# Pair sums of a three-layer interaction network: four 96-row matmuls with operands gathered by DMA through DRAM, in place of three 128-row ones

### What is the reference?

```python
def _cin_layer(X0, Xi, W, b):
    H = W.shape[0]                       # 128
    Wr = W.reshape(H, F0_, Fi)
    return jnp.einsum('hjk,bjd,bkd->bhd', Wr, X0, Xi) + b[None, :, None]
X0 = embedded_features                   # (1024, 39, 16)
Xi, res = X0, []
for W, b in Ws:
    Xi = _cin_layer(X0, Xi, W, b)
    res.append(Xi.sum(axis=2))
return jnp.concatenate(res, axis=1)      # (1024, 384)
```

### What was edited?

The 128 rows of a tile are cut in four quarters of 32 (two batch rows each). For a quarter, x2's high part is stacked twice and its low part once on 96 partitions (`stack`), against x's high, low and high part (`diag`), so that one matmul of 96 rows and 2 x 40 columns does what a quarter's share of the three did. As partitions change, both operands go through DRAM: x2's parts are written to `x2_parts` and read back by three DMAs a tile, x's parts to `xn_parts` and read back by six DMAs a step. The pair sum of tile n moves to before chunk 9 of tile n+2, its copy out to chunk 0 of tile n+3, and `layer2` four chunks later. The last two tiles keep the old form. x is loaded in three pieces, one in each of three tiles, with a semaphore for each.

```diff
-PAIR_AT, SAVE_AT, SPLIT_AT, XN_AT = 4, 6, 6, 4
-R_FROM, R_CHUNKS = CHUNKS + 8, 6
+PAIR_AT, SAVE_AT, SPLIT_AT, XN_AT = 9, 0, 6, 4
+R_FROM, R_CHUNKS = 2 * CHUNKS + 2, 6
+QUARTERS = 4
+QUARTER = P // QUARTERS
+QUARTER_B = TILE_B // QUARTERS
+STACK = 3
+STACKED = NTILES - 2
...
-        diag_h = [sb(f"diag_h{p}", [P, TILES, TILE_B, JX], F32R) for p in range(2)]
-        diag_l = [sb(f"diag_l{p}", [P, TILES, TILE_B, JX], F32R) for p in range(2)]
+        diag = [sb(f"diag{p}", [P, QUARTER_B, QUARTERS, TILES, JX], F32R) for p in range(2)]
+        diag_h = sb("diag_h", [P, NTILES - STACKED, TILE_B, JX], F32R)
+        diag_l = sb("diag_l", [P, NTILES - STACKED, TILE_B, JX], F32R)
+        stack = [sb(f"stack{p}", [P, QUARTERS, HID], F32R) for p in range(2)]
...
+            def put_xn(g):
+                sp.wait_ge(s_xnl, g + 1)
+                if g > 0:
+                    sp.wait_ge(s_diag[(g - 1) % 2], DIAG_LOADS * ((g - 1) // 2 + 1))
+                for part, rows in enumerate((xn_h, xn_l)):
+                    sp.dma_start(xn_parts[part], rows[:, :, :].bitcast(F32)).then_inc(s_xn_parts, 16)
+
             def place_diag(g):
-                sp.wait_ge(s_xnl, g + 1)
-                for diag, parts in ((diag_h, xn_h), (diag_l, xn_l)):
-                    for b in range(TILE_B):
+                sp.wait_ge(s_xn_parts, 32 * (g + 1))
+                if g > 1:
+                    sp.wait_ge(s_pair, TILES * (g - 1))
+                for over, part in enumerate((0, 1, 0)):
+                    for b in range(QUARTER_B):
+                        row = over * QUARTER + b * EMB
+                        quarters = xn_parts[part].rearrange("(q b d) t j -> b d q t j", b=QUARTER_B, d=EMB)
+                        sp.dma_start(diag[g % 2][row:row + EMB, b, :, :, :].bitcast(F32),
+                                     quarters[b]).then_inc(s_diag[g % 2], 16)
...
+            def put_x2(tile):
+                par = tile % 2
+                sp.wait_ge(s_x2h, tile + 1)
+                if tile >= 2:
+                    sp.wait_ge(s_stack[par], STACK_LOADS * (tile // 2))
+                sp.dma_start(x2_parts[par, 0], x2_h[par][:, :].bitcast(F32)).then_inc(s_x2_parts[par], 16)
+                sp.wait_ge(s_x2l, tile + 1)
+                sp.dma_start(x2_parts[par, 1], x2_l[par][:, :].bitcast(F32)).then_inc(s_x2_parts[par], 16)
+
+            def place_stack(tile):
+                par = tile % 2
+                sp.wait_ge(s_x2_parts[par], 32 * (tile // 2 + 1))
+                if tile >= 2:
+                    sp.wait_ge(s_pair, tile - 1)
+                for over, part in enumerate((0, 0, 1)):
+                    sp.dma_start(stack[par][over * QUARTER:(over + 1) * QUARTER, :, :].bitcast(F32),
+                                 x2_parts[par, part].rearrange("(q r) h -> r q h", r=QUARTER)
+                                 ).then_inc(s_stack[par], 16)
...
+            for tile in range(STACKED):
+                g, t = (tile + 1) // TILES, (tile + 1) % TILES
+                put_x2(tile)
+                place_stack(tile)
+                if g > 0 and g + 2 < NSTEPS and t < 3:
+                    if t == 0:
+                        sp.wait_ge(s_out0, g + 1)
+                    load_x(g + 2, SLOTS[t], SLOTS[t + 1], s_x[g % 2][t])
...
             def pair_sums(tile):
-                par, t = tile // TILES % 2, tile % TILES
+                g, t = tile // TILES, tile % TILES
                 if t == 0:
-                    pe.wait_ge(s_diag[par], DIAG_LOADS * (tile // TILES // 2 + 1))
-                pe.wait_ge(s_x2l, tile + 1)
...
-                split_matmul(pair_ps[:, :, :], x2_h[tile % 2][:, :], x2_l[tile % 2][:, :],
-                             diag_h[par][:, t, :, :], diag_l[par][:, t, :, :], True, True).then_inc(s_pair, 1)
+                    pe.wait_ge(s_diag[g % 2], DIAG_LOADS * (g // 2 + 1))
+                pe.wait_ge(s_stack[tile % 2], STACK_LOADS * (tile // 2 + 1))
+                pair_free(tile)
+                rows = STACK * QUARTER
+                for q in range(QUARTERS):
+                    last = pe.matmul(pair_ps[:, q * QUARTER_B:(q + 1) * QUARTER_B, :],
+                                     stack[tile % 2][0:rows, q, :], diag[g % 2][0:rows, :, q, t, :],
+                                     start=True, stop=True)
+                last.then_inc(s_pair, 1)
...
             def round_x2(tile):
                 act.wait_ge(s_x2, tile + 1)
                 if tile >= 2:
-                    act.wait_ge(s_pair, tile - 1)
+                    act.wait_ge(s_x2_parts[tile % 2], 32 * (tile // 2))
```

More of the change, by code:

```diff
@@ L117, in dve_through, with cin_kernel @@
     return ND * tile + CJ * max(0, tile - LAST_STEP) + fields_through(tile, c)
-def cin_kernel(nc, x_all, x_row, w0a, w0b, w1, w2, b0, b1, b2, out):
+def cin_kernel(nc, x_all, x_row, w0a, w0b, w1, w2, b0, b1, b2, out, x2_parts, xn_parts):
     with ExitStack() as ctx:
@@ L184, in cin_kernel @@
         s_second = [sem(f"s_second{q}") for q in range(3)]
-        s_x = [sem(f"s_x{p}") for p in range(2)]
+        s_x = [[sem(f"s_x{p}_{q}") for q in range(3)] for p in range(2)]
         s_xn = [sem(f"s_xn{p}") for p in range(2)]
         s_diag = [sem(f"s_diag{p}") for p in range(2)]
+        s_diag_last = sem("s_diag_last")
+        s_xn_parts = sem("s_xn_parts")
+        s_x2_parts = [sem(f"s_x2_parts{p}") for p in range(2)]
+        s_stack = [sem(f"s_stack{p}") for p in range(2)]
         s_store = sem("s_store")
@@ L233, in cin_kernel @@
         CHAIN = NA + 1
-        DIAG_LOADS = 16 * 2 * TILE_B
+        DIAG_LOADS = 16 * STACK * QUARTER_B
+        STACK_LOADS = 16 * STACK
         FIRST_SLOTS = (0, 2, 5, XSLOTS)
+        SLOTS = (0, 3, 6, XSLOTS)
+        PIECE = {2: 1, 5: 2}
         LANDED = {1: 1, 2: 1, 3: 1, 4: 2, 5: 2, 6: 2}
@@ L253, in load_xn @@
                 sp.dma_start(xn[g % 2][:, :, :], x_row[g * P:g * P + P, :, :]).then_inc(s_xn[g % 2], 16)
-            def place_diag(g):
-                sp.wait_ge(s_xnl, g + 1)
-                for diag, parts in ((diag_h, xn_h), (diag_l, xn_l)):
-                    for b in range(TILE_B):
-                        rows = slice(b * EMB, (b + 1) * EMB)
-                        sp.dma_start(diag[g % 2][rows, :, b, :].bitcast(F32),
-                                     parts[rows, :, :].bitcast(F32)).then_inc(s_diag[g % 2], 16)
+            def put_xn(g):
[4 more added lines that the diff above has]
+                    sp.dma_start(xn_parts[part], rows[:, :, :].bitcast(F32)).then_inc(s_xn_parts, 16)
@@ new lines, in place_last @@
+            def place_last(bs):
+                for rows_of, parts in ((diag_h, xn_h), (diag_l, xn_l)):
+                    for b in bs:
+                        rows = slice(b * EMB, (b + 1) * EMB)
+                        sp.dma_start(rows_of[rows, :, b, :].bitcast(F32),
+                                     parts[rows, TILES - (NTILES - STACKED):TILES, :].bitcast(F32)
+                                     ).then_inc(s_diag_last, 16)
+            def put_x2(tile):
[6 more added lines that the diff above has]
+                sp.dma_start(x2_parts[par, 1], x2_l[par][:, :].bitcast(F32)).then_inc(s_x2_parts[par], 16)
@@ L275, in _ @@
             sp.wait_ge(s_warm, 1)
[L276 to L287, removed]
+            sp.wait_ge(s_out0, 1)
+            for q in range(3):
+                load_x(2, SLOTS[q], SLOTS[q + 1], s_x[0][q])
+            sp.dma_start(w2_s[:, :, :].rearrange("p j h -> p (j h)"), w2).then_inc(s_w2, 16)
+            load_xn(1)
+            put_xn(0)
+            place_diag(0)
+            for tile in range(STACKED):
[6 more added lines that the diff above has]
+                    load_x(g + 2, SLOTS[t], SLOTS[t + 1], s_x[g % 2][t])
+                if g > 0 and g + 1 < NSTEPS and t == 0:
+                    sp.wait_ge(s_dve, TILES * ND * g)
+                    sp.wait_ge(s_act, TILES * NA * g)
                     load_xn(g + 1)
[L289 to L293, removed]
+                if g + 1 < NSTEPS and t == 2:
+                    put_xn(g + 1)
+                if g + 1 < NSTEPS and t == 3:
                     place_diag(g + 1)
+                if g + 1 == NSTEPS and t in (0, 1):
+                    place_last(range(t * TILE_B // 2, (t + 1) * TILE_B // 2))
             done = BATCH - GROUP_B
@@ L338, in layer1, with pair_free @@
                              w1_h[:, js, :], w1_l[:, js, :], True, True).then_inc(s_y[bank], 1)
-            def pair_sums(tile):
-                par, t = tile // TILES % 2, tile % TILES
-                if t == 0:
-                    pe.wait_ge(s_diag[par], DIAG_LOADS * (tile // TILES // 2 + 1))
-                pe.wait_ge(s_x2l, tile + 1)
+            def pair_free(tile):
                 if tile > 0:
@@ L349, in pair_sums, with pair_sums_last @@
                     pe.wait_ge(s_out2, tile // GROUP_TILES)
+            def pair_sums(tile):
+                g, t = tile // TILES, tile % TILES
+                if t == 0:
```

(45 more changed lines are left out.)

### What does the profiler show before the change?

One profiled execution on the slowest core, in us unless ns is written; L12 is line 12 of the kernel. 1 busy time (PEld: TensorE's weight loads), 2 busy tenths in 40 slices (PEclk: granted clock), 3 DMA queues, 4 the chain that ended last, 5 costly groups with the idle time before them and its releaser, 6 DMA issues.

```text
span 1165.6 us, 21579 instructions
## 1 busy us (share of the span) xinstructions
PE 1152.4 (99%) x5478; PEld 960.2 (82%) x5478; DVE 998.9 (86%) x2987; ACT 942.5 (81%) x3135; POOL 992.7 (85%) x1067
## 2 busy tenths in 40 slices
PE   7999999999999999999999999999999999999998
PEld 4788888888888888888888888888888888888887
DVE  6899996999879897899978999799997999969985
ACT  6888886888778887788868888588985888958873
POOL 6899996999969998799978999689996999969994
DMA  9322220222211222112222212222112222112000
GB/s 338 131 88 90 91 90 5 89 88 90 91 27 70 88 89 91 65 42 79 89 88 91 65 32 88 87 91 91 55 43 85 90 91 91 26 66 90 10 22 39
DMA packets 53756, 92.44 MB, mean 79 GB/s; under 512 B 42624, under 2 KB 47104, under 8 KB 49408
## 3 DMA queue, kind: packets, MB, share of 16 engines
q1 hardware_dynamic: 53056, 90.54, 22.3%
q10 hardware_dynamic: 576, 0.53, 0.1%
HBM read 84.21 MB, written 1.57 MB: 74 GB/s over the span
## 4 chain that ended last, share of the span: by engine, by line
PE 94%; POOL 2%; SPq 1%; DMA 1%; DVE 1%; ACT 1%; issue 0%; POOLq 0%; DVEq 0%; ACTq 0%
PE y L312 24%; PE y L310 24%; PE y L311 24%; PE third L361 6%; PE x_ps L310 4%; PE x_ps L312 4%; PE x_ps L311 4%; PE third L310 2%; PE third L311 2%; PE third L312 2%; POOL acc_a L696 1%; SPq L260 1%; DMA xa<-x_all 1%; POOL w_l L721 1%; PE x_ps L323 1%
## 5 line engine op out<-in xcount | busy, mean ns | idle before, releaser
L696 POOL TENSOR_TENSOR acc_a<-acc_a,prod 128x512 f32<-128x512 f32 x508 | 665.4, 1310 | 101.9 <-ACT prod L449 67.3
L449 ACT ACTIVATE prod<-y,xn 128x128 f32<-128x128 f32 x2032 | 584.5, 379 | 155.2 <-PE y L312 143.7
L584 DVE SCALAR_TENSOR_TENSOR acc_d<-y,xn,acc_d 128x128 f32<-128x128 f32 x2192 | 621.4, 342 | 71.2 <-PE y L312 66.2
L310 PE MATMUL y<-w_h,x_h 128*128 128x512 f32 (+1 forms) x1280 | 501.2, 392 | 2.1 <-DVE x_l L558 1.8
L312 PE MATMUL y<-w_h,x_l 128*128 128x512 f32 (+1 forms) x1280 | 497.7, 389 | 0.0
L311 PE MATMUL y<-w_l,x_h 128*128 128x512 f32 (+1 forms) x1280 | 496.5, 388 | 0.0
L312 PEld LDWEIGHTS y<-w_h,x_l 128*128 128x128 f32 x1280 | 240.5, 188 | 50.4
L310 PEld LDWEIGHTS y<-w_h,x_h 128*128 128x128 f32 x1280 | 241.1, 188 | 47.7 <-DVE x_l L558 2.1
L311 PEld LDWEIGHTS y<-w_l,x_h 128*128 128x128 f32 x1280 | 241.4, 189 | 46.1
L449 ACT ACTIVATE acc_a<-y,xn 128x128 f32<-128x128 f32 x512 | 146.9, 375 | 37.9 <-PE y L312 33.2
L419 ACT ACTIVATE z_h<-z 128x512 fp32r<-128x512 f32 (+1 forms) x220 | 135.1, 614 | 3.7 <-DVE z L539 2.4
(11 more groups left out here) (56 smaller groups left out, 754.3 us busy)
## 6 DMA issues: line engine op xcount, KB each, us to landing
xa<-x_all SPq DMA_DIRECT2D x30, 2304.0 KB, 8.7
diag_h<-xn_h SPq DMA_DIRECT2D x256, 10.0 KB, 1.8
diag_l<-xn_l SPq DMA_DIRECT2D x256, 10.0 KB, 1.8
xn<-x_row SPq DMA_DIRECT2D x32, 80.0 KB, 8.3
w_s<-w SPq DMA_DIRECT2D x1, 2496.0 KB, 15.1
pair<-w SPq DMA_DIRECT2D x9, 256.0 KB, 10.2
xa<-x_all SPq DMA_DIRECT2D x2, 1024.0 KB, 11.7
xa<-x_all SPq DMA_DIRECT2D x2, 768.0 KB, 9.7
```

The costliest lines, as they stand in the source:

```text
L310: pe.matmul(out_, w_h, m_h, start=start, stop=False)
L449: last = act.activation(dst[:, s, :], y[bank][:, s, :], ACT.Copy, scale=xn[g % 2][:, t, CJ * c + s:CJ * c + s + 1])
L584: step = dve.scalar_tensor_tensor(out=acc, in0=y[bank][:, s, :], scalar=x, in1=acc if f else b1_row[:, :], op0=ALU.mult, op1=ALU.add)
L696: return pool.tensor_tensor(out_, in0, in1, ALU.add)
```

### How long did it take before?

| | before |
|---|---|
| time, median of 3 (us) | 1166.64 (1166.33 to 1166.85) |
| the profiled execution's own time (us) | 1167.39 |
| its span (us) | 1165.6 |
| TensorE (PE) busy | 1152.4 us, 99% |
| weight loads (PEld) busy | 960.2 us, 82% |
| VectorE (DVE) busy | 998.9 us, 86% |
| ScalarE (ACT) busy | 942.5 us, 81% |
| GpSimd (POOL) busy | 992.7 us, 85% |
| granted TensorE clock, 50 to 1150 us | 1.00 |
| share of TensorE in the chain that ended last | 94% |

### Did it help?

The kernel now needs 0.94% more time.

| | before | after |
|---|---|---|
| time, median of 6 runs (us) | 1166.63 (1166.05 to 1166.86) | 1177.59 (1174.60 to 1180.88) |
| the profiled execution (us), its span | 1167.39, 1165.6 | 1174.60, 1172.8 |

The change makes the kernel slower: the ratio is 1.0094, with an interval of 1.0082 to 1.0106. The runs also spread over 6 us, where those of before spread over 0.8. The profiled execution is the fastest of the six, so its trace shows 7.2 us of the 11.

A forecast was written before the change was run, and what follows sets the result against it. TensorE was taken to bound the kernel: 1166.6 us, less 14 for shorter pair-sum slots, plus 6 of waits for operands, gave 1159 us. The range was 1145 to 1177 at 8 in 10.

The forecast's parts named there:

- the pitch of the short matmuls: Pair sum on TensorE: each 80-column matmul put at 0.08 us, between about 0.045 (continued line) and 0.115 (layer 2).
- the slot of 0.32 us: TensorE's time for a tile's four short matmuls, against 0.43 us for three long ones: 0.11 us saved.
- the gain of 14 us: TensorE's saving from the shorter pair-sum slot: 0.11 us, 126 times.
- The row was there: Profile row of layer 2 in the tail, the shortest stream with new 128-column weight loads: 8.97/78 = 0.115 us a matmul.
- The tie: From x2's low part on GpSimd to its pair sum: store, three gather issues and landing take 4.7 us, room 4.6 us.
- 6 us of waits: TensorE waiting for the gathered operand: 0.05 us a tile, 6 us in all; more called unlikely, as GpSimd catches up.
- The pieces of x and the later copies cost TensorE nothing: Loading x in pieces and copying pair sums out later were claimed to add no time on TensorE.
- The way to the other side: Short matmuls at layer 2's 0.115 us, slot 0.46 us (4 us more), 6 us of waits: 1176 us; slower by over 0.2%: 0.35.

### Why was the prediction wrong?

The main cause of the measured 0.94%: TensorE waits for operands that come through DRAM, and the slot of the short matmuls pays nothing back. From the end of x2 on GpSimd to the landing of the gather some 4.4 us pass. The place that the change gives the pair sum leaves mostly 0.1 to 0.6 us more than that at every fourth tile, and an operand that lands 0.5 to 2 us late stops TensorE. In the profile after the change these waits sum to 8.8 us: 4.0 behind gathers that took more than 2.4 us, 3.4 at the last two tiles behind a batch of other DMA issues, the rest at tiles with too little room or behind a late store. With the pair sums one tile later and the last DMA issues spread over more tiles, everything else of the change kept, the kernel took 1169.3 us; with the issues spread alone 1176.1; the changed kernel run again 1177.2. Beside all three, on two chips, the kernel before took 1168.1.

- **The step that failed: the pitch of the short matmuls, put at 0.08 us "in the middle", and the slot of 0.32 us made from it.** Up to the next layer-1 matmul the four take 0.36 us, 0.09 each, and the sum left out that this long matmul is then held up by 0.09 us as well. The slot is 0.45 us beside 0.44 before, so the gain of 14 us was zero, and 8 ns a tile the other way. The trace shows why: the slot is four weight loads in a row, 112 ns each. The first short one's load is hidden under the long matmul ahead; those of the other three and of the long one behind are not: 80 columns are through sooner than that (the second short matmul starts 40 ns after the first). With 64 weight columns instead of 128 and the same streamed columns (which leaves half of the pair sums out) the loads came 58 ns apart and the time fell from 1168.7 to 1156.75 us (one run). So the weight load sets the pitch, not the streamed columns. The change cut what was not the limit: it has four weight loads where three were, and before, each load was covered by 320 columns or more (0.147 us and up). The Trainium skill, page "TensorE: Matmul & The Clock Gate", section "LDWEIGHTS (loading the stationary operand)", says that the load goes by the number of columns and not of rows, at columns/1.2 ns, an estimate of 107 and 53 ns for 128 and 64. The trace agrees to 5 ns, with 112 and 58, and 96 rows here took the 112 ns that 128 rows take in layer 2.
- **The row was there.** Layer 2's stream, with 128 weight columns, ran at 0.115 us a matmul, and four of these make 0.46 us, the slot that came within 0.01. I took a value between it and a line continued from 320 and 512 columns down to 80. Such a line holds only while streaming covers the weight load.
- **The tie was seen, its spread not.** The forecast put the operand's way at 4.7 us against 4.6 us of room, and 6 us of waits. Measured: 4.4 us as a rule, 8.3 to 10.1 us of waits in the four profiles with the pair sums where the change put them. The store took 1.5 us and a gather 1.9; the issues stand 0.4 us apart, not 0.63. The mechanism held and the size was too small: the waits are single jumps of 0.1 to 1.8 us, and not a little in each tile. The row that the 4.6 us were read from was of the tightest fourth of the tiles, but not the tightest tile. In the trace before, the same stretch, old slot included, is 5.00 us there, 5.3 and more at most of the others, and 4.09 at tile 123, which waited 0.7 to 1.6 us in all four profiles. The spread of the runs from 1174.6 to 1180.9 us is not taken apart: the two below 1176 had a mean granted clock of 0.999, the other four of 0.996 to 0.997, so the clock may have a part in it beside the waits.
- **"The pieces of x and the later copies cost TensorE nothing": true along the way.** VectorE waited 1.5 us in one place for x, as much as before, and the lag stays flat between the jumps. Not foreseen were the sixteen issues for the last two tiles: in one queue ahead of x2's store, they make the last two of the new pair sums wait 1.8 and 1.6 us.
- **The way to the other side was named and came true:** matmuls no faster than layer 2's and 6 us of waits, 1176 us. It should have been the forecast; the range to 1177 just missed 1177.6. That its sum came so near is partly luck: its 4 us for the slot measured 1, its 6 us of waits 8.8, and that in the fastest of six runs, 3 us below their median.

### What carries over to other kernels?

Before a matmul is split in shorter ones, count the weight loads and not the streamed columns: find the shortest stream of matmuls with as many weight columns in the trace, take its pitch as the price of each short matmul, and look for the last of them at the long matmul behind the slot, which shows its own load. Here four at 112 ns made 0.45 us. An operand that goes through DRAM needs room for the late landings and not for the median one, at the tightest tile and not at a usual one. One tile more of distance took the waits away; it made the tail 2.3 us longer, and the whole came out even with the kernel before (1169.3 beside 1168.1 us, within the noise). On a queue that issues in order, put work with a deadline ahead of a batch without one.

### What did the runs show of the hardware?

- Weight loads that no stream covers stood 112 ns apart for 128 columns and 58 ns for 64, with the same 80 streamed columns in fp32r; it was 112 ns for 96 rows in the pair sum and for 128 rows in layer 2.
- 64 KB gathers from DRAM land 1.9 us after their issue, but 5 to 7% of them took 2.4 to 3.9 us, 82 of those 88 (four profiles) while instruction code was being loaded, which was so for 262 of the 1424 others.
- The granted clock fell to one half for 3.4 us at about 22 to 24 us in six of the seven profiles of changed kernels; their TensorE work up to there was the same as in the seventh, which kept it at 1.00 (the start of the warm-up apart). No run tells why. Near the end it fell again in four of them, each time behind a stretch in which TensorE had waited (1.6 us in the profile with the issues spread alone, 0.4 and 1.5 us in the one with the pair sums a tile later); the profile after the change waited 1.8 and 1.6 us at its end and kept it.
- 49 MB more DMA traffic left the pitch of the layer-1 matmuls where it was: 233 ns on average before, 234 after, the stretch at half the clock included.
